# Layers two and three of a graph network: the first graph's sums taken over raw rows, ahead of the batch's scale and shift

## The diff under test

For the first graph of layers two and three, the product with the adjacency is taken of the rectified rows before batch norm, in transposed form: 16 matmuls of 512 columns. 12 of them (layer two) or 5 (layer three) are issued in the tail of the stage before, in place of `keep_busy`, and the rest at the start of the layer. ScalarE multiplies the sums by the batch's scale as it copies them out of PSUM, TensorE projects them with `Wr`, and VectorE adds the shift's part: the projected shift times each row's share (row sum of the adjacency over its clipped degree). The projections of the first graph with `Wr` and its two `sums` go away. To carry data over the phase's end, the row buffers `o` and the PSUM banks are now shared by the three phases.

```diff
...
+AHEAD_GRAPHS = (6, 4)
+AHEAD_IN_FUSE = 12
+AHEAD_IN_LAYER = 5
...
-        o = [s.sb(f"o{i}", [P, NB, D], F32) for i in range(2)]
+        o = K["rows"]
...
-        prank = [s.ps(f"prank{i}", [P, HALF]) for i in range(NR)]
-        pmask = [s.ps(f"pmask{i}", [P, HALF]) for i in range(NM)]
-        misc = s.ps("misc", [P, HALF])
-        miscv = misc[:].rearrange("p (t d) -> p t d", d=D)
-        acc = s.ps("acc", [P, 3, HALF])
+        misc = K["ps_front"][:, 0, :]
+        miscv = misc.rearrange("p (t d) -> p t d", d=D)
+        acc = K["ps_front"][:, 1:4, :]
+        pmask = [K["ps_mid"][:, i, :] for i in range(NM)]
+        ahead = K["ps_mid"][:].rearrange("p k n -> p (k n)")
+        prank = [K["ps_back"][:, i, :] for i in range(NR)]
...
                     if b == B:
-                        keep_busy(t, K, pmask[0][:], 26)
-                    for st in range(NB):
+                        pe.wait_ge(r_ready, 2 * (B - 2) + 2)
+                        ahead_sums(t, ahead, o[B % 2], adjT[B % 2], range(0, 9))
+                        for use in misc_uses(b, 5):
+                            side_work(*use)
+                        ahead_sums(t, ahead, o[B % 2], adjT[B % 2], range(9, 10))
+                        for use in misc_uses(b, 6):
+                            side_work(*use)
+                        ahead_sums(t, ahead, o[B % 2], adjT[B % 2], range(10, AHEAD_IN_FUSE))
+                    for st in range(NB if b < B else 0):
                         if b < B:
...
+                    if b in AHEAD_GRAPHS:
+                        v.tensor_tensor(row_share(K, b, NB), summed[:, :, D], rdeg, ALU.mult)
...
+def row_share(K, g, nb):
+
+    return K["kb"][:, g * nb:(g + 1) * nb]
+
+
+def ahead_sums(t, out, rows, adjT, which):
+
+    for n in which:
+        half, jb = n // 8, n % 8
+        last = t.matmul(out[:, half * HALF:(half + 1) * HALF], rows[:, jb, :], adjT[:, jb, half * HALF:(half + 1) * HALF],
+                        start=(jb == 0), stop=(jb == 7))
+    return last
...
+        o = [K["rows"][(i + layer) % 2] for i in range(2)]
+        ratio = row_share(K, seq[0], NB)
         junk = s.sb("junk", [P, NB, D], BF16)
+        shifts = junk[:].rearrange("p t d -> p (t d)").bitcast(F32)[:, 0:D]
...
+        acc = [[accs[i][:, k, :].rearrange("p (e d) -> p e d", d=D) for k in range(2)] for i in range(2)]
+        ahead = K["ps_mid"][:].rearrange("p k n -> p (k n)")
+        sumsT = zz[0][:].rearrange("p t d -> p (t d)")
...
+                        if i == 0:
+                            sp.wait_ge(ahead_done, 2)
+                        else:
+                            sp.wait_ge(adj_used, i)
                         for c in range(2):
                             load(scratch["keptT"], seq[i + 2], i % 2, c, loaded)
...
+                    elif kind[0] == "c":
+                        pe.wait_ge(shifts_ready, 1)
                     elif i == 0 and half == 0:
                         pe.wait_ge(first_half, 1)
                     else:
                         pe.wait_ge(hT_ready, i + 1)
+                    if kind[0] == "c":
+                        t.matmul(ring[n % NS][:, 0, :], shifts, K[f"Wr{layer}"][:], start=True, stop=True).then_inc(ring_ready, 1)
+                        return
...
+                def ahead_projected(k):
+
+                    pe.wait_ge(sumsT_ready, k + 1)
+                    for ib in range(k * HB, (k + 1) * HB):
+                        mm = t.matmul(acc[0][k][:, ib % HB, :], sumsT[:, ib * P:(ib + 1) * P], K[f"Wr{layer}"][:], start=True, stop=True)
+                    mm.then_inc(sums_ready, 1)
+
+                done_before = AHEAD_IN_FUSE if layer == 1 else AHEAD_IN_LAYER
+                if done_before < NB:
+                    ahead_sums(t, ahead, K["rows"][(layer + 1) % 2], adjT[0], range(done_before, NB)).then_inc(ahead_done, 1)
+                ahead_sums(t, ahead, K["rows"][(layer + 1) % 2], adjT[0], range(max(NB, done_before), 2 * NB))\
+                    .then_inc(ahead_done, 1 if done_before < NB else 2)
+                for kind in kinds[2:6]:
                     project(0, kind)
-                for i in range(B + 1):
+                project(0, "c0")
+                for k in range(2):
+                    ahead_projected(k)
+                for kind in kinds[0:2]:
+                    project(1, kind)
+                for kind in kinds[2:6]:
+                    project(1, kind)
+                for i in range(1, B + 1):
                     if i < B:
-                        pe.wait_ge(z_ready, i * 2 + 2)
+                        pe.wait_ge(z_ready, i * 2)
...
                         pe.wait_ge(acc_free, B - 1)
-                        keep_busy(t, K, acc[B % 2][0][:].rearrange("p e d -> p (e d)"), 12)
+                        if final:
+                            keep_busy(t, K, acc[B % 2][0].rearrange("p e d -> p (e d)"), 12)
+                        else:
+                            ahead_sums(t, ahead, o[B % 2], adjT[B % 2], range(0, 3))
                         project(i - 1, "r1")
+                        if not final:
+                            ahead_sums(t, ahead, o[B % 2], adjT[B % 2], range(3, AHEAD_IN_LAYER))
...
+                def ahead_copy(half):
+                    act.wait_ge(ahead_done, half + 1)
+                    cols = slice(half * HALF, (half + 1) * HALF)
+                    a.activation(sumsT[:, cols], ahead[:, cols], ACT.Identity, scale=w["col"][:, 4:5]).then_inc(sumsT_ready, 1)
+
                 batch_deviation(nc, act, K, w)
+                act.wait_ge(cols_ready, 1)
                 for half in range(2):
-                    z_copy(0, half)
+                    ahead_copy(half)
...
+                def shift_sums():
+
+                    n = use_number[(0, "c0")]
+                    dve.wait_ge(ring_ready, n + 1)
+                    for ib in range(NB):
+                        out = o[0][:, ib, :]
+                        v.scalar_tensor_tensor(out, ring[n % NS][:, 0, :], ratio[:, ib:ib + 1], out, ALU.mult, ALU.add)
+                    dve.drain().then_inc(ring_free[n % NS], 1)
...
                 batch_columns(nc, dve, K, w, layer - 1)
+                dve.sem_inc(cols_ready, 1)
                 for half, done in ((0, first_half), (1, hT_ready)):
                     cols = slice(half * HALF, (half + 1) * HALF)
                     v.tensor_scalar(hT[:, cols], turned(T8, seq[0])[:, cols], w["col"][:, 4:5], w["col"][:, 5:6], ALU.mult, ALU.add)\
                         .then_inc(done, 1)
+                v.tensor_copy(shifts, w["col"][:, 5:6].to_broadcast([P, D])).then_inc(shifts_ready, 1)
                 beside(0)
+                shift_sums()
                 for i in range(B + 1):
...
-        fuse_phase(nc, z, A, K, scratch)
         with Scope(nc, "next") as s:
             first_loaded = [s.sem(f"first_loaded{i}") for i in range(2)]
-            layer_phase(nc, z, A, K, scratch, 1, [(i + B - 2) % B for i in range(B)], None)
-            layer_phase(nc, z, A, K, scratch, 2, [(i + B - 4) % B for i in range(B)], first_loaded)
+            with ExitStack() as between:
+                for name, banks in (("ps_front", 4), ("ps_mid", 2), ("ps_back", 2)):
+                    K[name] = between.enter_context(nc.psum_tensor(f"k_{name}", [P, banks, HALF], F32))
+                K["rows"] = [between.enter_context(nc.sbuf_tensor(f"k_rows{i}", [P, z.NB, D], F32)) for i in range(2)]
+                fuse_phase(nc, z, A, K, scratch)
+                layer_phase(nc, z, A, K, scratch, 1, [(i + B - 2) % B for i in range(B)], None)
+                layer_phase(nc, z, A, K, scratch, 2, [(i + B - 4) % B for i in range(B)], first_loaded)
...
```

More of the change, by code:

```diff
@@ L1295, in side_copy @@
                     if kind == "turn_h":
-                        a.activation(hT[:, cols], misc[:], ACT.Copy).then_inc(hT_ready, 1)
+                        a.activation(hT[:, cols], misc, ACT.Copy).then_inc(hT_ready, 1)
                     elif kind == "turn_r":
-                        a.activation(turned(T8, b)[:, cols], misc[:], ACT.Copy).then_inc(rT_ready, 1)
+                        a.activation(turned(T8, b)[:, cols], misc, ACT.Copy).then_inc(rT_ready, 1)
                     else:
@@ L1373, in masked_rows @@
                         rows = adjT[b % 2][:, pb, sl]
-                        v.scalar_tensor_tensor(rows, pmask[n % NM][:], -0.5, rows, ALU.is_lt, ALU.mult)
+                        v.scalar_tensor_tensor(rows, pmask[n % NM], -0.5, rows, ALU.is_lt, ALU.mult)
                         dve.drain().then_inc(masked, 1)
@@ L1507, in layer_phase @@
         row_bits = s.sem("row_bits")
-        ring = [s.ps(f"ring{i}", [P, HB, D]) for i in range(NS)]
-        acc = [[s.ps(f"acc{i}{k}", [P, HB, D]) for k in range(2)] for i in range(2)]
+        ring = [K["ps_front"][:, i, :].rearrange("p (e d) -> p e d", d=D) for i in range(NS)]
+        accs = [K["ps_mid"], K["ps_back"]]
```

(39 more changed lines are left out.)

## The program it belongs to

```python
def _sage(x, adj, Wr, Wx, b, mf):
    deg = jnp.clip(jnp.sum(adj, axis=-1, keepdims=True), 1.0, None)
    agg = jnp.einsum('bij,bjd->bid', adj, x) / deg
    out = agg @ Wr + x @ Wx + b
    nrm = jnp.maximum(jnp.linalg.norm(out, axis=-1, keepdims=True), NORM_EPS)
    return out / nrm * mf[..., None]
def _bn(x, g, b):
    m = jnp.mean(x, axis=(0, 1))
    v = jnp.var(x, axis=(0, 1))
    return (x - m) * jax.lax.rsqrt(v + BN_EPS) * g + b
...
    h1 = _bn(jax.nn.relu(_sage(x, adj_d, Wr1, Wx1, b1, mf)), g1, be1)
    h2 = _bn(jax.nn.relu(_sage(h1, adj_d, Wr2, Wx2, b2, mf)), g2, be2)
    h3 = _bn(jax.nn.relu(_sage(h2, adj_d, Wr3, Wx3, b3, mf)), g3, be3)
    xc = jnp.concatenate([h1, h2, h3], axis=-1) * mf[..., None]
    return (xc @ Wl + bl) * mf[..., None]
```

## Baseline

| what | value |
|---|---|
| three runs | 1207.94, 1210.57, 1211.97 us; median 1210.57 us |
| span of the profiled execution | 1209.9 us, 27058 instructions |
| TensorE matmul busy | 1118.8 us, 92% |
| VectorE busy | 769.9 us, 64% |
| ScalarE busy | 612.2 us, 51% |
| layer two starts / layer three starts (us from the span's start) | 585.1 / 762.9 |

### Profiler output for the unedited kernel

One profiled execution on the slowest core, in us unless ns is written; L12 is line 12 of the kernel. 1 busy time (PEld: TensorE's weight loads), 2 busy tenths in 40 slices (PEclk: granted clock), 3 DMA queues, 4 the chain that ended last, 5 costly groups with the idle time before them and its releaser, 6 DMA issues. The chain is left out here.

```text
span 1209.9 us, 27058 instructions
## 1 busy us (share of the span) xinstructions
PE 1118.8 (92%) x9755; PEld 925.1 (76%) x9771; DVE 769.9 (64%) x2819; ACT 612.2 (51%) x1616; POOL 112.9 (9%) x127
## 2 busy tenths in 40 slices
PE   4899889998799999999899999999999899996998
PEld 4899866665499999998699999899998455543554
DVE  5899677868667777775435454454455555556973
ACT  3788666777657777773223434223335433314350
POOL 2333100000000000000000000223241101100000
PEclk9899988988799999999899999999999999998999
DMA  8957312211256777773157571176675265535911
GB/s 322 342 220 279 130 18 33 34 21 24 97 204 263 275 278 274 275 278 155 53 218 301 190 299 57 53 273 250 242 297 190 91 269 203 224 139 207 398 39 53
DMA packets 105530, 228.93 MB, mean 189 GB/s; under 512 B 34544, under 2 KB 53168, under 8 KB 105392
## 3 DMA queue, kind: packets, MB, share of 16 engines
q1 hardware_dynamic: 104672, 227.07, 50.8%
q10 hardware_dynamic: 720, 0.07, 0.0%
HBM read 185.70 MB, written 37.75 MB: 185 GB/s over the span
## 5 line engine op out<-in xcount | busy, mean ns | idle before, releaser
L1581 PE MATMUL lay_acc<-lay_z,k_keepadj 128*128 128x128 f32 x1024 | 117.0, 275 | 0.0
L1581 PE MATMUL lay_acc<-lay_z,k_otheradj 128*128 128x128 f32 x1024 | 117.0, 275 | 0.0
L1581 PEld LDWEIGHTS lay_acc<-lay_z,k_keepadj 128*128 128x128 f32 x1024 | 115.6, 192 | 0.0
L1581 PEld LDWEIGHTS lay_acc<-lay_z,k_otheradj 128*128 128x128 f32 x1024 | 115.6, 192 | 0.0
L1631 ACT ACTIVATE lay_junk<-lay_o 128x128 bf16<-128x128 f32 x128 | 37.8, 297 | 122.9 <-DVEq L1726 122.9
L1701 DVE TENSOR_TENSOR lay_o<-lay_ring,k_vec 128x512 f32<-128x512 f32 x32 | 22.1, 692 | 102.4 <-PE lay_ring L1574 102.4
L331 PE MATMUL att_acc<-att_rhs,att_adjT 128*128 128x130 f32 x512 | 62.2, 287 | 15.1 <-DMA att_adjT<-in_adj_cols 14.5
L331 PEld LDWEIGHTS att_acc<-att_rhs,att_adjT 128*128 128x128 f32 x512 | 61.5, 202 | 15.6 <-issue 15.6
L1680 POOL TENSOR_TENSOR k_low<-k_vec,k_mask 128x256 f32<-128x256 f32 x32 | 21.2, 664 | 535.4 <-DVEq L1716 531.9
L1639 ACT ACTIVATE lay_o<-lay_o,lay_nrm 128x128 f32<-128x128 f32 x128 | 39.4, 389 | 53.9 <-DVE lay_nrm L1737 53.9
L1238 PE MATMUL fuse_acc<-fuse_z,k_otheradj 128*128 128x129 f32 x512 | 61.9, 275 | 0.0
(11 more groups left out here) (311 smaller groups left out, 2523.1 us busy)
## 6 DMA issues: line engine op xcount, KB each, us to landing
k_keepadj<-in_adj_cols SPq DMA_DIRECT2D x28, 1024.0 KB, 10.0
k_keepadj<-keptT SPq DMA_DIRECT2D x12, 2048.0 KB, 11.5
k_otheradj<-keptT SPq DMA_DIRECT2D x12, 2048.0 KB, 11.1
att_adjT<-in_adj_cols SPq DMA_DIRECT2D x16, 1024.0 KB, 8.0
k_otheradj<-in_adj_cols SPq DMA_DIRECT2D x16, 1024.0 KB, 9.6
keptT<-k_keepadj SPq DMA_DIRECT2D x16, 1024.0 KB, 4.9
keptT<-k_otheradj SPq DMA_DIRECT2D x16, 1024.0 KB, 5.1
k_keepadj<-in_adj_cols SPq DMA_DIRECT2D x8, 2048.0 KB, 11.1
```

Of the source, the lines that this page charges most:

```text
L1581: mm = t.matmul(acc[i % 2][k][:, ib % HB, :], adjT[i % 2][:, jb, ib * P:(ib + 1) * P], zz[i % 2][:, jb, :], start=(jb == 0), stop=(jb == N ...
```

## Measured

The kernel now needs 1.5% less time.

The changed kernel takes 1192.54 us (median of four runs, 1192.03 to 1193.41) against 1211.07 us before (median of four runs), a ratio of 0.985 with a 95% interval of 0.9835 to 0.9865: 18.5 us faster.

A forecast was written before the change was run, and what follows sets the result against it. TensorE was taken to set the pace in layers two and three, starving only at the two seams. Gains of about 12.9 us at layer two and 5.8 us at layer three sum to 18.7 us: 1192 us, range 1187 to 1198.

The forecast's parts named there:

- The main cause is the one it named: Layers two and three: TensorE sets the pace and starves only at two seams; real sums fill those gaps.
- 14.3 us of sums go per layer, and 16 matmuls of 512 columns at 0.86 us come: Layers two and three: the first graph's two halves of sums, 14.3 us per layer, give way to 16 matmuls, 0.86 us each.
- Full clock at layer two's head once the tail is filled: Layer two's head: four matmuls, 3.4 us, replace 3.1 us of useless work at clock 0.54; full clock expected.
- The way to slower that was named: After the barrier, clock near half through both heads; 14.3 and 20.3 us of matmuls double, 1227 us; chance of slower 0.03.
- About 12.9 us at layer two: Layer two, twelve of sixteen matmuls in the tail: 14.3 us less 1.35 us, gain about 12.9 us.
- The last tail matmuls did hold the barrier, as forecast: Tail ahead of layer two: the last two matmuls hold the barrier about 0.3 us.
- The second graph's projections wait perhaps 0.6 us for VectorE: Layer two's head: z of the second graph waits perhaps 0.6 us for VectorE.
- 1.6 us for three terms: Layer three: the shift, the wait for VectorE (GpSimd active there too) and the barrier cost about 1.6 us together.
- About 5.8 us at layer three: Layer three: eleven matmuls, 9.45 us, in the head, 2.5 us of it waiting anyway; net 6.9 us, gain 5.8 us.
- The sum: Layers two and three together: gains of about 12.9 and 5.8 us make 18.7 us, giving 1192 us.
- VectorE's and ScalarE's additions are off the path: Layers two and three: the work added on VectorE and ScalarE is off the path; no size given.

## Looking back

### Why the prediction was right

The prediction, 1192 us in a range of 1187 to 1198, was met by 1192.54 us. The main cause is the one it named: in layers two and three TensorE is the bound (before, busy for 143.9 of the 149.2 us from layer two's second graph to layer three), its idle stretches lie at the two layer changes, and the change puts a graph's real sums there. With the same new algebra but none of those matmuls ahead of the barriers, the kernel took 1210.4 us, level with before (1210.67 us). A low clock early in both heads cost this kernel about 3.2 us, so most of the gain is left to the place of the matmuls. With more useless matmuls in the old kernel's first tail, which brought the full clock to layer two's head but moved no sums, it took 1211.86 us. With the change at layer two alone it took 1196.85 us, at layer three alone 1204.7 us; the gains of 13.8 and 6.0 us add to about the whole.

Point by point:

- "14.3 us of sums go per layer, and 16 matmuls of 512 columns at 0.86 us come": measured, four of them in layer two's head took 3.51 us (582.87 to 586.38; 3.4 forecast) and eleven in layer three's 9.51 us (747.96 to 757.47; 9.45 forecast).
- "Full clock at layer two's head once the tail is filled": the granted clock was 1.00 there, after 0.54 before. More useless matmuls in the old tail had the same effect on the clock. The way to slower that was named, a low clock through both heads at a cost of 34.6 us, did not come about, and its price was far too high: with all 16 matmuls behind the barrier the granted clock was 0.55 and 0.57 in the first 3.2 and 3.5 us of the two heads and 1.00 and 0.98 in the next 12, and this cost about 1.5 and 1.8 us (15.2 and 15.5 us against 13.75, from 0.86 us a matmul).
- "About 12.9 us at layer two": its tail and head are 13.3 us shorter. The transposes at full clock shortened the tail, which the forecast left out: the second took 0.65 us, 1.11 us before. The last tail matmuls did hold the barrier, as forecast: with the change VectorE idles 1.24 us between its last statistics and the next phase, without it 0.88 us (the two rows below, VectorE's first of layer two before and after).
- "The second graph's projections wait perhaps 0.6 us for VectorE": in layer two this was sized too small, the wait is 0.78 us. In layer three it is 1.12 us, about what the forecast left for it there (1.6 us for three terms, of which the shift and the barrier had 0.15 and 0.3 us in layer two); the operation waited for takes 1.15 us there (0.81 us in layer two) while GpSimd adds a bias beside it (that GpSimd is the cause was not tried).
- "About 5.8 us at layer three": its head is 6.3 us shorter, and 0.4 us of that is returned in layer two's tail, where the last two sums delay the barrier. Net 5.95 us. With layer three's change alone, layer two was longer by the same 0.4 us, with layer two's alone by none. The sum has no term for the 0.45 us that layer three's rest is longer. There the last transposes wait 0.43 us for ScalarE (916.70 below), where they had not waited before. The two kernels with only one of the layers changed have no such wait, and why it comes is open.
- "VectorE's and ScalarE's additions are off the path": the additions for the shift, 2.15 us on VectorE, run beside the second graph's projections, and the sums that follow start without a wait.

```profile
585.11 0.59 DVE L1465 BATCH_NORM_AGGREGATE lay_col<-k_bnpart 128x2 f32<-128x96 f32 x1 [0.88 <-PEq L140]
```

```profile
582.87 0.59 DVE L1492 BATCH_NORM_AGGREGATE lay_col<-k_bnpart 128x2 f32<-128x96 f32 x1 [1.24 <-PEq L143]
```

What the sum did not have is what comes behind the layers. The same twelve matmuls at the start of the following phase took 2.75 us before, at full clock, and 4.41 us after, where the clock fell about 0.9 us into them:

```profile
940.43 2.75 PE L1459 MATMUL gcn_agg<-k_fore,k_ident 128*128 128x512 fp8e5 x12 [2.17 <-PEq L140]
...
```

```profile
916.70 0.63 PE L1612 MATMUL k_ps_front<-k_ident,k_rows 128*128 128x128 f32 x4 [0.43 <-ACT k_rows L1703]
919.53 4.41 PE L1486 MATMUL gcn_agg<-k_fore,k_ident 128*128 128x512 fp8e5 x12 [2.20 <-PEq L143]
...
```

In this pair, too, the first fence is before and the second after. The granted clock after, in front of the fall and behind it, stands last but two in each of these windows:

```profile
919.53:920.40 0.87, 0.87 (x5) 0.39 (x6) 0.58 (x1) 0.22 (x1) 0.00 (x0) 1.00 1.02 419
920.60:923.80 3.20, 3.20 (x9) 1.28 (x8) 1.99 (x10) 1.74 (x3) 0.00 (x0) 0.50 0.79 317
```

The following phase's first product with an adjacency started 13.05 us into it before and 13.95 us after, so 0.9 us went back there in the runs traced. The closeness of 1192 to 1192.54 is thus partly luck. From the tail to the end of the layers the gain was 18.8 us, where 18.7 had been forecast: some 0.5 us more than forecast in the two layer changes, and the 0.45 us that had no term. Outside that stretch the two traced runs differ by 2.1 us ahead of it, which is within the scatter of six kernels (4.65 us), and by 1.3 us the other way behind it.

### What to carry to other kernels

Where a barrier waits for a statistic that is applied as an affine map, the linear work on the raw data can run ahead of it, and scale and shift are put on its result. What this is worth is not the work's length but the idle time it lands in: the same matmuls behind the barrier brought nothing here, and would have brought about 3 us at full clock (an estimate). Price it for each seam by itself, as work removed less work that sticks out of the gap, and check what the moved work then holds up, here the two barriers by 0.36 and 0.38 us.

### What the runs showed of the hardware

Around a gap, TensorE's clock could stay at full speed or fall to the lower of its two levels (2.4 and 1.2 GHz, granted clock 1.00 and 0.50) with the same code at that place. Over six kernels and the three phase starts of each, eighteen in all, it stayed full in all five cases where TensorE had idled 0.83 to 0.95 us at the barrier. Of the thirteen cases with 2.17 to 2.25 us of idle there, it stayed full in six and was low in seven. In three of these, all ahead of layer two, it had fallen before the barrier, while TensorE waited between two groups of short transposes (before: 1.00 from 580.15 to 580.90 us, 0.50 from 581.75 us). In the other four it was still full when the matmuls began again, and fell 0.2 to 0.9 us into them, as in the two windows above. What decides between staying and falling is open. The low clock cost 0.5 to 0.9 us of a head that mostly waits anyway, and about 1.5 and 1.8 us where 16 real matmuls stood in it (15.2 and 15.5 us against 13.75, an estimate from 0.86 us a matmul).

The Trainium skill ("TensorE: Matmul & The Clock Gate", Part 1) describes two levels, the low one as the default that activity releases, and the count of slow matmuls as varying from run to run of one kernel. The traces agree on the two levels. On the variation they agree as far as one traced run of each kernel can show it: the same twelve matmuls at the start of the phase behind the layers took 2.75 us in four of the kernels and 4.4 us in the other two.
